# A second tile of each group multiplied by ScalarE, in a two-layer graph network on one core

### What is the reference?

```python
h = jnp.maximum(_layernorm(x, axis=-1), 0.0)          # of the nodes
# _forward(x=h, emb=edge_attr_3, ...), per edge e:
xs = jnp.concatenate([x[edge_src, :8], x[edge_dst, :8]], axis=1)
xv = jnp.concatenate([x[edge_src, 8:].reshape(E, 8, 3), x[edge_dst, 8:].reshape(E, 8, 3)], axis=1)
h = 2.0 ** 0.5 * jax.nn.relu(emb @ W1 / 10.0 ** 0.5)  # 16 values of an edge
w = (h @ W2 / 16.0 ** 0.5).reshape(E, 7, MUL, MOUT)   # weights of an edge
s_out = PW_S * (einsum('eu,euw->ew', xs, wa_s) + INV_SQRT3 * einsum('eui,ei,euw->ew', xv, y1, wb_s))
...
s_act = TANH_GAIN * jnp.tanh(s_out)
gates = TANH_GAIN * jnp.tanh(g_out)
edge_ftr = jnp.concatenate([s_act, (gates[:, :, None] * v_out).reshape(E, 24)], axis=1) * norm[:, None]
return jax.ops.segment_sum(edge_ftr, edge_dst, num_segments=N)
```

### What was edited?

ScalarE multiplies tiles 1 and 3 of a group instead of tile 3 alone; VectorE's multiplication of tile 1 goes. ScalarE's multiplication of tile 1 stands first in its list for a group, ahead of `first_parts` of the next group. `take_emb` (a copy of the turned embedding) moves up behind `first_parts`, ahead of `gates` and `second_parts`. `halve` waits for ScalarE's product of tile 1. The gathers of tiles 20 to about 33 each wait for a later or the same product than before.

```diff
--- before.py
+++ after.py
@@ -44,7 +44,10 @@
     UNITS = 5
     KU = SLOTS * VU
     TACT = 3
-    NDV = GA - 1
+    BY_SCALAR = (1, 3)
+    BY_VECTOR = (0, 2, 4, 5, 6)
+    NDV = len(BY_VECTOR)
+    NSC = len(BY_SCALAR)
     CH = 7
     NCH = UNITS * GA // CH
     DP = 124
@@ -463,9 +466,9 @@
 
         def tile_read(g, t):
 
-            if t == TACT:
-                return None, g + 1
-            return g * NDV + ((t if t < TACT else t - 1) + 1), None
+            if t in BY_SCALAR:
+                return None, g * NSC + BY_SCALAR.index(t) + 1
+            return g * NDV + BY_VECTOR.index(t) + 1, None
 
         N_LOADS = 2 * 3 + 2 + GA + 3 + 1
         N_STACKS = 3 * SLOTS
@@ -598,10 +601,8 @@
                     pool.wait_ge(s_lo, 1)
                 elif 15 < t < 20:
                     pool.wait_ge(s_turned, t - 15)
-                elif 20 <= t < AHEAD:
-                    pool.wait_ge(s_tens, min(t - 19, 2))
-                elif t >= AHEAD:
-                    pool.wait_ge(s_tens, t - AHEAD + 1)
+                elif t >= 20:
+                    pool.wait_ge(s_tens, max(t - AHEAD + 1, (3 * (t - 19) + 3) // 4))
 
             pool.wait_ge(s_src, 16 * 3)
             pool.wait_ge(s_idx, 1)
@@ -741,14 +742,14 @@
                     nc.scalar.copy(stackT[b][:, c * CH:(c + 1) * CH, :].rearrange("c u e -> c (u e)"),
                                    turn[(b + c) % 2][0:KU, :].bitcast(BF16)[:, 0:CH * P]).then_inc(s_turned, 1)
 
-            def multiply(g, b):
-                act.wait_ge(s_tens, g * GA + (TACT + 1))
+            def multiply(g, b, t):
+                act.wait_ge(s_tens, g * GA + (t + 1))
                 if past(g, 0):
-                    act.wait_ge(s_sumB, g)
-                bank = tens[(b + TACT) % 2][:, :].rearrange("p (a c) -> p a c", a=2)
+                    act.wait_ge(s_sumA if t < TACT else s_sumB, g)
+                bank = tens[(b + t) % 2][:, :].rearrange("p (a c) -> p a c", a=2)
                 for j in range(HID):
-                    last = nc.scalar.activation(prod[:, 2 * TACT:2 * TACT + 2, j, :], bank[:, :, j * OG:(j + 1) * OG],
-                                                ACT.Copy, scale=hid[:, b, TACT, j:j + 1])
+                    last = nc.scalar.activation(prod[:, 2 * t:2 * t + 2, j, :], bank[:, :, j * OG:(j + 1) * OG],
+                                                ACT.Copy, scale=hid[:, b, t, j:j + 1])
                 last.then_inc(s_tact, 1)
 
             def flags(g, b):
@@ -783,16 +784,17 @@
 
                 g = k * 2 + b
                 next1, next2 = fits(g + 1), fits(g + 2)
+                multiply(g, b, BY_SCALAR[0])
                 if next1:
                     first_parts(g + 1)
+                    take_emb(g + 1)
                 if past(g, 0):
                     gates(g - 1)
                 if next1:
                     second_parts(g + 1)
-                    take_emb(g + 1)
                 if next2:
                     stage_emb(g + 2)
-                multiply(g, b)
+                multiply(g, b, BY_SCALAR[1])
                 if next2:
                     square(g + 2)
                 if g in SLICE1:
@@ -1322,12 +1324,13 @@
 
             def halve_rest(g):
                 v.drain()
-                dve.wait_ge(s_tact, g + 1)
+                dve.wait_ge(s_tact, (g + 1) * NSC)
                 v.tensor_tensor(prod[:, 2 * TACT:, 0:HID // 2, :], prod[:, 2 * TACT:, 0:HID // 2, :],
                                 prod[:, 2 * TACT:, HID // 2:, :], ALU.add).then_inc(s_half2, 1)
 
             def halve(g):
                 v.drain()
+                dve.wait_ge(s_tact, g * NSC + 1)
                 v.tensor_tensor(prod[:, 0:2 * TACT, 0:HID // 2, :], prod[:, 0:2 * TACT, 0:HID // 2, :],
                                 prod[:, 0:2 * TACT, HID // 2:, :], ALU.add).then_inc(s_half, 1)
 
@@ -1438,7 +1441,6 @@
                 multiply(g, b, 0)
                 if past(g, 0):
                     halve_rest(g - 1)
-                multiply(g, b, 1)
                 if next1:
                     normalize(g + 1)
                 if next2:
```

### What did one profiled run look like?

The page is one execution under the profiler, slowest core; times in us unless marked ns, Lnnn a source line. Parts: engine busy times, 40 slices in busy tenths (PEclk is TensorE's granted clock), DMA queues, the critical chain, the costliest instruction groups (busy, mean ns, idle before and its releaser), DMA issues.

```text
span 1457.8 us, 14565 instructions
## 1 busy us (share of the span) xinstructions
PE 747.3 (51%) x4324; PEld 597.1 (41%) x4324; DVE 958.5 (66%) x1689; ACT 646.3 (44%) x1646; POOL 867.2 (59%) x795
## 2 busy tenths in 40 slices
PE   0246666766566666666663323453554299950000
PEld 0135555655455555555552212232222199950000
DVE  5467878787878787878755872654469899960000
ACT  0355766666666666666643462544442022210000
POOL 6665666665656666654006876566660078877775
PEclk9977777777768777768775566666556555555555
DMA  3211111112111112110126347556630000000000
GB/s 61 71 23 48 36 35 41 31 44 77 23 54 36 36 38 58 37 47 20 43 87 146 62 36 61 74 57 77 61 34 24 0 8 10 9 10 9 10 10 9
DMA packets 40515, 60.29 MB, mean 41 GB/s; under 512 B 17347, under 2 KB 30935, under 8 KB 40182
## 3 DMA queue, kind: packets, MB, share of 16 engines
q0 software_dynamic: 25184, 12.32, 12.4%
q1 hardware_dynamic: 12074, 46.84, 9.9%
q10 hardware_dynamic: 3180, 0.21, 0.2%
HBM read 40.33 MB, written 19.36 MB: 41 GB/s over the span
## 4 chain that ended last, share of the span: by engine, by line
DVE 35%; POOL 14%; PE 14%; issue 12%; DVEq 11%; another core or an unknown queue 7%; ACT 5%; SPq 1%; DMA 1%; POOLq 0%; ACTq 0%
POOL out_dram L647 14%; PE sums L1004 8%; DVE h1d_or_products L1340 5%; DVE h1d_or_products L1326 3%; ACT below L840 3%; DVE h1d_or_products L1331 2%; DVE dstat L1359 2%; DVE xin L1370 2%; DVE dcen L1365 2%; DVEq L1324 2%; DVEq L1330 2%; DVEq L1299 1%; DVE dstat L1350 1%; DVE agg_or_stacks L1317 1%
## 5 line engine op out<-in xcount | busy, mean ns | idle before, releaser
L614 POOL DMA_INDIRECT x_rows<-in_x,src_index x196 | 201.7, 1029 | 184.3 <-PE tens L998 113.5
L647 POOL DMA_INDIRECT out_dram<-agg_or_stacks,scatter_index x196 | 216.4, 1104 | 138.7 <-DVE agg_or_stacks L1704 76.6
L638 POOL DMA_INDIRECT agg_or_stacks<-run_sums,sum_row_index x196 | 220.7, 1126 | 99.5 <-issue 56.9
L614 POOL DMA_INDIRECT x_rows<-in_x,dst_index x196 | 224.3, 1145 | 64.9 <-issue 64.9
L1004 PE MATMUL sums<-h1d_or_products,ident 128*128 128x144 f32 (+1 forms) x896 | 234.4, 437 | 35.4 <-DVE h1d_or_products L1326 26.7
L1340 DVE TENSOR_TENSOR h1d_or_products<-tens,hid 128x768 f32<-128x768 f32 x168 | 157.1, 950 | 114.6 <-PE tens L998 97.2
L1004 PEld LDWEIGHTS sums<-h1d_or_products,ident 128*128 128x128 f32 x896 | 207.9, 291 | 46.7 <-DVE h1d_or_products L1326 30.5
L1072 PE MATMUL small<-one_column,steps 128*128 128x1 f16 x196 | 38.2, 195 | 150.6 <-DVE steps L1492 76.6
L1072 PEld LDWEIGHTS small<-one_column,steps 128*128 128x128 f16 x196 | 24.9, 127 | 181.6 <-DVE steps L1492 82.2
L750 ACT ACTIVATE h1d_or_products<-tens,hid 128x48 f32<-128x48 f32 x448 | 87.5, 325 | 0.0
L741 ACT COPY stack_turned<-turnB 96x896 bf16<-96x896 bf16 x42 | 37.9, 902 | 108.6 <-PE turnB L980 76.1
(11 more groups left out here) (274 smaller groups left out, 2204.7 us busy)
## 6 DMA issues: line engine op xcount, KB each, us to landing
src_everywhere<-src_by_columns SPq DMA_DIRECT2D x14, 896.0 KB
xin<-in_x SPq DMA_DIRECT2D x27, 449.5 KB
out_dram<-xin SPq DMA_DIRECT2D x27, 449.5 KB
x_rows<-in_x,src_index POOLq DMA_INDIRECT x196
x_rows<-in_x,dst_index POOLq DMA_INDIRECT x196
run<-run_sums SPq DMA_DIRECT2D x1, 3136.0 KB
agg_or_stacks<-run_sums,sum_row_index POOLq DMA_INDIRECT x196
out_dram<-agg_or_stacks,scatter_index POOLq DMA_INDIRECT x196
```

Source lines behind the costliest of these rows:

```text
L614: nc.gpsimd.indirect_dma_start(xs[:, t, side, :], None, x, bass.IndirectOffsetOnAxis(ap=idx[:, t:t + 1], axis=0)).then_inc(s_gath[g % LEAD ...
L638: nc.gpsimd.indirect_dma_start(aggr[:, t, :], None, rs, bass.IndirectOffsetOnAxis(ap=ridx[:, t:t + 1], axis=0)).then_inc(s_rsg[g % LEAD2], 16)
L647: nc.gpsimd.indirect_dma_start(out, bass.IndirectOffsetOnAxis(ap=sidx[:, t:t + 1], axis=0), aggr[:, t, :], None, bounds_check=N - 1, oob_i ...
```

### How long did it take before?

| | |
|---|---|
| median of 3 runs | 1458.06 us (1450.68 to 1458.97) |
| the profiled execution, its time | 1459.78 us |
| the profiled execution, its span | 1457.8 us |
| VectorE busy | 958.5 us, 66% of the span |
| GpSimd busy | 867.2 us, 59% |
| TensorE matmul busy | 747.3 us, 51% |
| ScalarE busy | 646.3 us, 44% |
| VectorE's share of the chain that ended last | 35% |
| stretch 400 to 450 us: VectorE, ScalarE, TensorE busy | 41.40, 33.05, 32.63 us of 50 |
| VectorE's multiplication of one tile (168 of them) | 950 ns |

### What was expected?

VectorE carries layer one's loop, but its hand-over to ScalarE and back has little slack; about 14 groups losing 1.9 us and 12 losing 3 sum to 62 us, giving 1520 us, range 1490 to 1542.

### What happened to the run time?

New time over old: 1.034, so slower.

The changed kernel takes 1504.34 us (median of 10 runs, 1500.14 to 1506.53) against 1455.43 us before (10 runs); the ratio is 1.034, 95% interval 1.0315 to 1.0364. It is slower by 3.4%, about 49 us.

A forecast was written before the change was run, and what follows sets the result against it.

The forecast's parts named there:

- the hand-over had little slack: Between VectorE and ScalarE in layer one's groups: the gate waited 1.31 us for VectorE, in a lighter group for nothing.
- VectorE's 0.95 us would turn into waiting: The multiplication time taken from VectorE per group becomes waiting, first for `first_parts`, then for the gate.
- the other two parts: The moved copy adds 0.26 us to ScalarE's hand-over stretch; the gathers' new waits matter once, by a microsecond or two.
- everything behind follows in order and hides nothing: Messages, tile 2, halving and TensorE's sums follow the delayed gate in order and hide none of the loss.
- The size, 62 us: Predicted loss over layer one: about 14 groups at 1.9 us and 12 at 3 us.
- the later start of the messages: VectorE's messages after the gate move from 423.83 to near 425.7, 1.9 us later; about 3 us in lighter groups.
- the gate waited for nothing in a lighter group: With no wait of the gate for VectorE there, nearly the whole of 3.4 us is lost, about 3.
- The way to the other side: ScalarE's products fall into its 2.45 us wait, saving VectorE's 27 us: near 1432 us; faster by over 1% given 0.07.

### Why was the prediction right, and by how much its size was off?

The main cause: ScalarE works through its list in order, and the change put 16 instructions, 3.1 us a group, between the copy that ends ScalarE's wait and `first_parts`, the table load and the gate, on which VectorE waits to go on with the loop. VectorE's messages, the first thing that needs the gate, start 10.63 us after the end of `halve_rest` (VectorE's last addition of the group before) instead of 8.70, and the group takes 26.50 us instead of 24.52 (means of 24 groups). That makes 47.5 us; the groups at both ends bring the loss to 48.5 us from the first `halve` to the last, of the 49 us measured. With the same instructions moved ahead of that copy, into the 2.4 us for which ScalarE waits there, and nothing else changed, the kernel took 1440.44 us, 0.7% less than before the change, instead of 1504 us. The Trainium skill, "PSUM — Partial Sum Buffer", section "Engine vs sequencer instructions", says that ScalarE's and VectorE's queues are strictly first in, first out. The trace agrees: in the two groups read line by line `first_parts` starts 2.95 and 2.94 us after the first of the products, when the last of them has started.

That the hand-over had little slack, and that VectorE's 0.95 us would turn into waiting: right. VectorE waited 26.9 us in all for `first_parts` and 21.0 us for the gate, where it had waited 0.3 us for the gate before. With a spare multiplication of 0.95 us put back on VectorE, the messages started as late as without it in three groups of four (10.72 to 10.75 against 10.66 to 10.74 us). The kernel as a whole took 0.6% more with it (ratio to the kernel before 1.040 against 1.034), on another chip, and what the fourth group of four and the other chip have to do with that is open.

That the other two parts, the earlier copy of the embedding and the new waits of the gathers, matter little: right. With them alone the kernel took 1449.72 us, 0.9973 of the time before.

That everything behind follows in order and hides nothing: right. From the messages to the next `halve` it took 3.51 us before and 3.46 after, and from there to the end of `halve_rest` 12.32 and 12.41 us.

The size, 62 us against 49 measured, was off in one term, the later start of the messages. It was put at 1.9 us in the heavier groups and 3 in the lighter ones; the heavier ones are those (two of four) in which VectorE, beside the messages, both scales one slice of the node rows for another part of the program and sums the next. Measured from the end of `halve_rest`, it was 1.2 and 1.5 us in the two heavier kinds and 2.4 and 2.7 in the two lighter ones. That the gate waited for nothing in a lighter group was read from one group: in the other lighter kind, where VectorE scales a slice and sums none, it did wait in the kernel before, 0.3 to 0.5 us in five of six groups. The sum had laid the recorded durations end to end, 7.4 us from the start of the copy to the end of the gate; the changed kernel takes 7.14 us, since the products, `first_parts` and the copy of the embedding each start 0.1 to 0.2 us ahead of the recorded end of the instruction before (the products at 413.07 us, with the copy's end at 413.17). The copy itself also ended 0.16 us earlier (4.35 against 4.51 us after `halve_rest`). Together 0.44 us a group, or 11 us over the 26 groups of the sum, of the 13 by which it was too large.

The Trainium skill, "ScalarE: Activation LUTs", section "What ACT_TABLE_LOAD costs", says that ACTIVATE instructions back to back overlap by about 93 ns. The trace agrees in kind, with more here: 16 products took 3.12 us and one 0.325 us, so that they start 0.186 us apart and overlap by 0.14 us. The same section of the Trainium skill puts the table load at about 1283 ns. The trace agrees with 1.28 us.

The way to the other side, the products falling into ScalarE's 2.45 us of waiting, was priced at 1432 us. With the products moved there the kernel took 1440.44 us: they run for 3.13 us, longer than the wait, the copy behind them came later (5.39 against 4.51 us after `halve_rest`), and the groups in which VectorE scales no slice, one in four, took 24.86 us against 23.27 before the change.

Two other causes could be asked for. In the changed kernel ScalarE holds the PSUM buffer of tile 1 longer than VectorE did, so that TensorE's product of tile 3 waits for it, 49.8 us in all. But TensorE's timeline shows room behind it:

```profile
416.34 0.48 PE L996 MATMUL tens<-w_scalar_stacks,stack_turned 96*128 96x384 bf16 x2 [1.22 <-ACT h1d_or_products L751]
...
417.89 0.77 PE L973 MATMUL small<-w1bd,embT 70*128 70x112 f32 x2 [0.90 <-ACT embT L722]
...
422.12 0.95 DVE L1343 TENSOR_TENSOR h1d_or_products<-tens,hid 128x768 f32<-128x768 f32 x1
...
423.22 0.80 PE L996 MATMUL tens<-w_scalar_stacks,stack_turned 96*128 96x384 bf16 x2 [4.56 <-DVE h1d_or_products L1343]
```

The product of tile 3 starts at 416.34 us behind ScalarE, the next matmul, that of the hidden values, at 417.89, and then TensorE waits until VectorE has read tile 2 (422.12 us plus 0.95): the product of tile 4 starts at 423.22 us after 4.56 us of idle time. The late buffer is inside that, and so it is in all 21 groups with this wait: TensorE then idles for 3.8 us or more before the product of tile 4, until VectorE has read tile 2. And TensorE's clock is not the cause. A stretch of 600 us of layer one in the kernel before (busy us of PE, PEld, DVE, ACT, POOL, then the granted clock, the DMA share and GB/s):

```profile
100.00:700.00 600.00, 385.36 (x2533) 325.13 (x2534) 488.06 (x748) 395.18 (x877) 362.80 (x329) 0.75 0.17 42
```

The same stretch of the changed kernel:

```profile
100.00:700.00 600.00, 360.21 (x2382) 301.41 (x2383) 433.61 (x667) 431.95 (x1164) 354.29 (x318) 0.74 0.16 40
```

The granted clock, a mean over its two levels (1.2 and 2.4 GHz), is 0.74 of full speed against 0.75 before, and one matmul of the sums takes 441 ns on average against 437.

### What carries over to other kernels?

An engine that is half idle is not free: what counts is where in its list the moved work stands, and whether somebody waits on the next instruction behind it. Look for the stretch in which the engine itself waits, and put the work there; with the same 16 instructions a group the kernel was 3.4% slower when they stood in one place and 0.7% faster when they stood in another. When two engines hand over to each other within a loop, count the slack of the hand-over (here 1.31 us or none) before giving either of them more to do, and lay its instructions by start to start, not by their durations.

### What was not expected?

In the first group the step from the first `halve` to the second took 33.94 us before and 30.48 us after, and it differs from kernel to kernel: 27.97 us with the new waits of the gathers and VectorE multiplying, 34.28 us with the old waits, but 35.69 us in one kernel with the new waits on a second chip. In the kernel before TensorE's records of that stretch end at 80.99 us, and ScalarE's copy of a turned chunk starts at 88.48 us, with a releaser that the trace does not name:

```profile
80.66 0.33 PE L998 MATMUL tens<-w_vector_stack,agg_or_stacks 96*128 96x128 bf16 x3
...
88.48 0.90 ACT L741 COPY stack_turned<-turnB 96x896 bf16<-96x896 bf16 x1 [10.33 <-remote]
```

Whether the gathers cause it is not settled.
